# Language-model tower: projection weights issued behind the token rows and folded by GpSimd, tile 0's token bias from the split bias rows

### Which function is being tuned?

```python
logits = b
for k in range(order):                      # order 4, vocab 1024
    logits = logits + Wt[k][x[..., k]]
h = logits
h = h + attn(layernorm(h))                  # h @ Win.T + bin, 4 layers, @ Wout.T + bout
h = h + ffn(layernorm(h))                   # int8-like gate, up, down
```

### What was edited?

SyncE issues the projection weights `win` directly behind the token row numbers; `ident` goes to ScalarE's queue. GpSimd folds `win` in three halving additions between the gathers of tile 0 and those of tile 1. The token part of the bias rows is a transfer of its own with its own semaphore, ahead of the rest. Tile 0's token bias comes from these rows, between its second and third context, with `win_total` behind it; the float row, its load and its product are gone. `bin_all` has a semaphore of its own, awaited where it is read. The wait for the remaining bias rows stands ahead of `mlp_biases(0, 0)`.

```diff
@@ block.sync
             sp.dma_start(tok_rows[:, :], d["tok_rows"]).then_inc(s("loaded_ids"), 16)
-            sp.dma_start(ident[:, :], d["ident"]).then_inc(s("loaded_ident"), 16)
+            sp.dma_start(win[:, :, :], d["win"]).then_inc(s("loaded_win"), 16)
             sp.dma_start(lnl[:, :], d["lnl"]).then_inc(s("loaded_lnl"), 16)
-            sp.dma_start(bin_all[:, :], spread_rows("bin", C)).then_inc(s("loaded_win"), 16)
-            sp.dma_start(win[:, :, :], d["win"]).then_inc(s("loaded_win"), 16)
+            sp.dma_start(bin_all[:, :], spread_rows("bin", C)).then_inc(s("loaded_bin"), 16)
 
             sp.wait_ge(s("spread_split"), 1)
             sp.wait_ge(s("zeros_ready"), 2)
             for n in range(BIAS_PARTS):
-                sp.dma_start(bias_rows[n:n + 1, :], spread_parts[:, n, :]).then_inc(s("bias_moved"), 16)
+                sp.dma_start(bias_rows[n:n + 1, TOK_PART * SPREAD:], spread_parts[TOK_PART:, n, :])\
+                    .then_inc(s("tok_moved"), 16)
+            for n in range(BIAS_PARTS):
+                sp.dma_start(bias_rows[n:n + 1, 0:TOK_PART * SPREAD], spread_parts[0:TOK_PART, n, :])\
+                    .then_inc(s("bias_moved"), 16)
@@ block.gpsimd
+            def fold_win():
+
+                pool.wait_ge(s("loaded_win"), 16)
+                src, n = win, KV // 2
+                for step in range(3):
+                    if step:
+                        pool.wait_ge(s("fold_step"), step)
+                    g.tensor_tensor(win_folds[:, 0:n, :], src[:, 0:n, :], src[:, n:2 * n, :], ALU.add)\
+                        .then_inc(s("fold_step"), 1)
+                    src, n = win_folds, n // 2
...
             for k in range(ORDER):
                 gather(0, k)
+            fold_win()
             for k in range(ORDER):
                 pool.wait_ge(gathered[0][k], 16)
                 gather(1, k)
@@ block.scalar
             act.dma_start(cols[:, :, :], d["cols"]).then_inc(s("loaded_cols"), 16)
+            act.dma_start(ident[:, :], d["ident"]).then_inc(s("loaded_ident"), 16)
             act.dma_start(spread[:, 0, :], d["rows"]).then_inc(s("loaded_spread"), 16)
-            act.dma_start(tok_row[:, :], d["rows"].rearrange("a b -> (a b)")[ROW_TOK:ROW_END]
-                          .rearrange("(a n) -> a n", a=1)).then_inc(s("loaded_row"), 16)
@@ block.tensor
             def tok_bias(t):
-                pe.wait_ge(s("bias_moved"), 16 * BIAS_PARTS)
+                pe.wait_ge(s("tok_moved"), 16 * BIAS_PARTS)
...
             def win_total():
 
-                pe.wait_ge(s("folded"), 1)
-                t_.matmul(psum[:, BANK_SUMS, 0:C], minus_ones[:, :], win_folded[:, :], start=True, stop=True)\
+                pe.wait_ge(s("fold_step"), 3)
+                t_.matmul(psum[:, BANK_SUMS, 0:C], minus_ones[:, :], win_folds[:, 0, :], start=True, stop=True)\
                     .then_inc(s("win_summed"), 1)
...
-            tok_float_bias(0)
...
-            context(0, 0)
+            context(0, 0, start=True)
             context(0, 1)
+            tok_bias(0)
+            win_total()
             context(0, 2, stop=True)
-            win_total()
...
-            pe.wait_ge(s("loaded_win"), 32)
+            pe.wait_ge(s("loaded_win"), 16)
...
             pe.wait_ge(s("summed", 1), 2)
+            pe.wait_ge(s("bias_moved"), 16 * BIAS_PARTS)
             mlp_biases(0, 0)
@@ block.vector
-            def fold_win():
-                dve.wait_ge(s("loaded_win"), 32)
-                v.tensor_reduce(win_folded[:, :], win[:, :, :].rearrange("p k c -> p c k"), mybir.AxisListType.X,
-                                ALU.add).then_inc(s("folded"), 1)
...
                 dve.wait_ge(s("centred", t), 1)
+                dve.wait_ge(s("loaded_bin"), 16)
                 dve.wait_ge(s("ln_rstd", t), LN_EMBED + 1)
...
             v.memset(minus_ones[:, :], -1.0).then_inc(s("consts_ready"), 1)
-            v.memset(ones_row[:, :], 1.0).then_inc(s("ones_ready"), 1)
...
             for level in range(DOUBLINGS - 1):
-                if level == DOUBLINGS - 2:
-                    fold_win()
                 double_products(level)
                 double_sums(level)
```

More of the change, by code:

```diff
@@ L50, in tower_kernel @@
     SPREAD = ROW_END // P
+    TOK_PART = ROW_TOK // SPREAD
     DOUBLINGS = P.bit_length() - 1
@@ L82, in tower_kernel @@
         spread = sb("spread", [P, 2, SPREAD])
-        tok_row = sb("tok_row", [1, V])
-        ones_row = sb("ones_row", [1, P])
-        win_folded = sb("win_folded", [P, C])
+        win_folds = sb("win_folds", [P, KV // 2, C])
         bin_all = sb("bin_all", [P, C])
@@ L173, in half @@
             return x[:, h * HALF:(h + 1) * HALF]
-        once = """loaded_ids loaded_row loaded_cols loaded_ident loaded_spread loaded_win loaded_wout loaded_lnl
+        once = """loaded_ids loaded_cols loaded_ident loaded_spread loaded_win loaded_wout loaded_lnl
         loaded_ffn loaded_wg loaded_wu loaded_wd consts_ready zeros_ready const_pool prep_step root_step
-        size_ready radius_ready diag_ready spread_split bias_moved ones_ready folded rot_ready win_summed
+        size_ready radius_ready diag_ready spread_split tok_moved bias_moved loaded_bin fold_step rot_ready win_summed
         sums_copied lnw_turned lnw_copied carry_ready carry_step""".split()
@@ L470, in tok_bias @@
                     t_.matmul(psum[:, PAIR_FIRST[t] + h, :], bias_ones[:, :], bias_rows[:, at:at + HALF], start=False,
[L471 to L477, removed]
                               stop=False, skip_group_check=True)
```

### What does the profiler show before the change?

How to read it: one execution, slowest core, us unless ns; L and a number is a source line. 1 busy time by engine, 2 the same in 40 slices (tenths; PEclk the granted TensorE clock), 3 DMA queues, 4 the chain that set the end, 5 groups by cost and what they waited for, 6 DMA issues and landing times.

```text
span 110.3 us, 1505 instructions; the slowest of 8 cores (109.0 to 110.3 us)
## 1 busy us (share of the span) xinstructions
PE 86.9 (79%) x487; PEld 59.9 (54%) x493; DVE 84.0 (76%) x295; ACT 37.5 (34%) x79; POOL 31.6 (29%) x51
## 2 busy tenths in 40 slices
PE   0299999988966968799999999999865967657520
PEld 0129745933856948688878787877422224322200
DVE  6789997989984579576967696708399996989791
ACT  1357301300401213121221404040747998743300
POOL 4572443321023247424152332301206000000530
PEclk9999999999996799999999999999999599999997
DMA  2489999976998989999999940000000000000054
GB/s 34 49 265 230 288 318 281 279 192 163 265 325 245 243 97 235 145 157 175 160 172 172 160 98 9 0 0 0 0 0 0 0 0 0 0 0 9 0 203 177
DMA packets 5770, 14.20 MB, mean 129 GB/s; under 512 B 1537, under 2 KB 1793, under 8 KB 5378
## 3 DMA queue, kind: packets, MB, share of 16 engines
q0 software_dynamic: 1584, 7.34, 30.7%
q1 hardware_dynamic: 3888, 6.72, 24.5%
q10 hardware_dynamic: 290, 0.04, 0.3%
HBM read 16.17 MB, written 1.05 MB: 156 GB/s over the span
## 4 chain that ended last, share of the span: by engine, by line
PE 48%; DVE 30%; ACT 8%; POOL 4%; issue 4%; DMA 3%; ACTq 1%; DVEq 0%
PE psum L571 9%; PE psum L584 7%; PE psum L530 6%; PE psum L484 5%; PE psum L548 4%; PE psum L627 4%; PE psum L477 3%; POOL rs L265 3%; DMA tok_row<-in_rows 3%; DVE st_row L895 2%; DVE mv L900 2%; ACT part L413 2%; PE psum L671 2%; DVE n L905 2%; ACT q_t L419 2%
## 5 line engine op out<-in xcount | busy, mean ns | idle before, releaser
L265 POOL TENSOR_TENSOR rs<-mv,half_exp 128x1 f32<-128x1 f32 x22 | 13.4, 618 | 37.6 <-DVE mv L900 37.6
L530 PE MATMUL psum<-rdiag,n 128*128 128x128 f32 x36 | 8.4, 335 | 4.1 <-DVE rdiag L911 3.8
L343 ACT COPY z<-psum 128x128 f32<-128x128 f32 x8 | 2.1, 267 | 24.9 <-PE psum L530 24.9
L571 PE MATMUL psum<-z,w 128*128 128x128 f32 x64 | 10.0, 304 | 0.4 <-ACT z L343 0.4
L584 PE MATMUL psum<-w,hid 128*128 128x128 f32 x64 | 10.2, 287 | 0.0
L256 POOL DMA_INDIRECT part<-in_tok_table,tok_rows x8 | 7.9, 982 | 8.0 <-DMA part<-in_tok_table,tok_rows 5.2
L484 PE MATMUL psum<-part,ident 128*128 128x512 f32 x20 | 9.6, 621 | 0.0
L571 PEld LDWEIGHTS psum<-z,w 128*128 128x128 f32 x64 | 8.6, 209 | 1.6 <-ACT z L343 1.5
L530 PEld LDWEIGHTS psum<-rdiag,n 128*128 128x128 f32 x36 | 5.8, 203 | 6.6 <-DVE rdiag L911 6.0
L584 PEld LDWEIGHTS psum<-w,hid 128*128 128x128 f32 x64 | 8.4, 194 | 1.4 <-ACT hid L348 1.3
L895 DVE BATCH_NORM_STATS2 st_row<-psum 128x6 f32<-128x128 f32 x16 | 4.7, 296 | 4.1 <-PE psum L584 2.1
(11 more groups left out here) (161 smaller groups left out, 193.8 us busy)
## 6 DMA issues: line engine op xcount, KB each, us to landing
w<-in_w SPq DMA_DIRECT2D x8, 256.0 KB, 6.1
wg<-in_wg POOLq DMA_DIRECT2D x1, 1024.0 KB, 13.6
wu<-in_wu POOLq DMA_DIRECT2D x1, 1024.0 KB, 18.4
wd<-in_wd POOLq DMA_DIRECT2D x1, 1024.0 KB, 24.1
out<-part SPq DMA_DIRECT2D x4, 256.0 KB, 2.2
win<-in_win SPq DMA_DIRECT2D x1, 512.0 KB
wout<-in_wout SPq DMA_DIRECT2D x1, 512.0 KB, 8.4
inv_g<-in_inv_gate SPq DMA_DIRECT2D x1, 512.0 KB, 9.2
```

Source lines behind the costliest of these rows:

```text
L265: g.tensor_tensor(rs[:, t, :], mv[:, t, 1:2], half_exp[:, 0:1], ALU.pow).then_inc(s("ln_rstd", t), 1)
L530: return t_.matmul(psum[:, bank, 0:P], src[:, t, :], rdiag[:, t, :], start=False, stop=True, skip_group_check=True)
L571: last = t_.matmul(psum[:, BANK_W1 + k // 2, k % 2 * P:(k % 2 + 1) * P], w1[:, l, k * P:(k + 1) * P], z[:, t, :], start=False, stop=True, ...
```

### How fast was the old version?

| what | value |
|---|---|
| time, median of 3 runs | 113.41 us (112.86 to 113.59) |
| the profiled execution's own time | 112.41 us |
| its span in the profile (slowest core, core 2) | 110.3 us |
| spans of the 8 cores | 109.0 to 110.3 us |
| busy: TensorE products | 86.9 us (79%) |
| busy: VectorE | 84.0 us (76%) |
| busy: ScalarE | 37.5 us (34%) |
| busy: GpSimd | 31.6 us (29%) |
| DMA | 14.20 MB, 129 GB/s mean over the span |

### What was expected?

TensorE's queue was taken as the bound: unbroken work falls from 13.55 to 10.9 us, starts at about 6.1 us and ends at about 17.1 us, 1.2 us earlier, the rest moving along; 112.2 us, range 111.1 to 113.6 us.

### Faster or slower?

Slower: a run takes 8.1% more time than it did.

| what | before | after |
|---|---|---|
| time, median | 113.5 us (112.86 to 113.88, 4 runs) | 122.43 us (122.02 to 123.12, 4 runs) |
| ratio | | 1.0815, 95% interval 1.0752 to 1.0878 |
| the profiled execution's own time | 112.41 us | 122.02 us |
| its span (slowest core, core 2 in both) | 110.3 us | 120.2 us |
| spans of the 8 cores | 109.0 to 110.3 us | 114.2 to 120.2 us |

The kernel is 8% slower, and a range of 111.1 to 113.6 us was forecast. Every core is slower by 4 us or more, and the cores now differ by 6 us, where they differed by 1.3.

A forecast was written before the change was run, and what follows sets the result against it.

The forecast's parts named there:

- GpSimd's fold: Additions on GpSimd: about 2.6 us, finished before TensorE asks for the result, delaying tile 1's gathers only within their slack.
- the sum of TensorE's work: TensorE's queue ahead of the first embedding sum: unbroken work falls from 13.55 to 10.9 us, ending 1.2 us earlier.
- the 10.9 us: TensorE's unbroken work after the change, running from about 6.1 us to about 17.1 us.
- the two bias products: bf16 products on TensorE ahead of the last context product, at most 0.38 us each, with the 3.75 us taken out.
- VectorE's lost reduction was hidden: Claim that the reduction VectorE no longer does was hidden before; no size given.
- 6.1 us: Start of TensorE's work, which needs lnl: issued at about 3.0 us, with 2.98 us to land.
- The clock: Strongest way to slower: context products stay at the slow rate some five passes more, ending about 0.9 us later; 114.3 us.
- The last gather should land near 15.3 us: Tile 0's last gather, landed by 16.70 us before, estimated near 15.3 us because the weights leave 1.4 us earlier.
- the 3.75 us of float product: Float bias product at the head of TensorE's unbroken work, 3.75 us that the change takes out.

### Why was the prediction wrong?

The forecast was 112.2 us, from TensorE's work alone, with the first embedding sum 1.2 us earlier. Measured were 122.43 us against 113.5 us.

**The main cause.** The first embedding sum, on which the whole tower hangs, starts 2 to 4 us later (19.1 to 21.8 us, before 16.8 to 17.9 us), because both of its inputs come late, each on its own. The token part of the bias rows (three small transfers, which bring tile 0's token bias from the split tile into three rows) keeps TensorE waiting: with load order and fold put back, so that only the token part was left of the change, the kernel still took 118.72 us against 113.35 us. And VectorE's tables, which precede the sum in its queue, end late, because the bias rows land later and GpSimd's fold holds VectorE up: with only the float row put back it took 117.29 us against 112.92 us. In the profiled execution of the changed kernel VectorE was the later one on six cores, the slowest among them, and TensorE on two. The two losses, 5.4 and 4.4 us, add up to 9.8 us; the change cost 8.9 us. That is no proof that they add: a sum waits for the later of its inputs, and more than half of the slowest core's loss lies behind it.

**The step that failed** is the sum of TensorE's work: it took the 10.9 us as unbroken, and it let the first sum hang on TensorE alone. It priced the two bias products at 0.38 us each and gave no time at all to the split and the transfers that they now wait for. In the changed kernel the bias product began between 15.1 and 18.0 us, on six of eight cores right after a wait for the transfer. And where TensorE was in time, VectorE was not: on the slowest core TensorE was through at 17.9 us, 0.4 us earlier than before, and the sum came 4.2 us later.

The missing price stood in the trace of the kernel before. There the bias rows were needed only near 24 us, so no wait shows when they land, but the packets do. The three transfers were issued from 6.42 to 8.23 us on core 2; SyncE's queue moved nothing between 8 and 10 us and 432 packets between 10 and 17 us. Here are its rows for the windows 10 to 11, 14 to 15 and 16 to 17 us (columns: packets, MB, share of the 16 DMA engines):

```profile
q1 hardware_dynamic: 11, 0.00, 0.8%
q1 hardware_dynamic: 97, 0.01, 7.5%
q1 hardware_dynamic: 1, 0.00, 0.1%
```

A product that waits for such a transfer comes near 16 us; with the 2.55 us that TensorE then needed behind the wait (15.37 to 17.92 us on the slowest core after), TensorE would end near 18.6 us by estimate, no earlier than the 18.31 us of before.

**Why that transfer is slow** is shown in part. With 32 instead of 29 partitions in it, and nothing else changed, the kernel took 118.71 us instead of 122.43 us; with order and fold put back as well 115.54 us instead of 118.72 us, and the latest bias product came at 16.3 us instead of 20.2 us. The Trainium skill (DMA: Bandwidth & Descriptors, Why a DMA increments its semaphore by 16 and not by 1) says that a transfer is spread over the largest number of engines, up to 16, that divides the outermost size of both its sides; by that 29 rows go through one engine, the other 99 through eleven, and 32 and 96 through sixteen. The traces agree, if each engine ends its share of a transfer with one small packet: with order and fold put back, SyncE's queue moved these packets, MB and share in the kernel with 29 rows and in the one with 32:

```profile
q1 hardware_dynamic: 3876, 6.72, 21.9%
q1 hardware_dynamic: 3936, 6.72, 22.2%
```

The bytes are the same and the packets 60 more, all of them under 512 bytes; 3 x (16 + 16) less 3 x (1 + 11) is 60. What is left is the time until the first of these packets moves: on core 2 about 4 to 5.5 us after the issue began, with 32 rows, in the kernel before and with 29 rows, beside gathers that keep the DMA engines over 90% busy. That part was not taken apart.

**"VectorE's lost reduction was hidden"** was true, and the wrong question. Before, VectorE finished its tables at 17.07 us, 0.48 us ahead of TensorE, with the 1.90 us reduction among them. On the slowest core after, the bias rows cost it 2.0 us (first cast at 7.22 instead of 5.24 us), the held-up cast 1.7 us, gaps 2.6 us, and some stretched small operations the rest; the reduction gave back 1.9 us. VectorE was ready 4.7 us later than before, and the sum came 4.2 us later. That moving loads forward can push others back stood in the diff: the 64 KB of `ident` now went ahead of the bias rows in ScalarE's queue, beside the 512 KB of weights. With both put back the first cast came at 4.9 to 5.8 us again; which of the two it was, no run separates. The forecast followed only `lnl`, and that landed at 7.17 us rather than 6.1 us. Even this near miss is partly luck: `lnl` was issued at 1.63 us and not at 3.0 us, as the weights' issue took 0.42 us and not 1.87 us, and then took 5.5 us to land and not 2.98 us.

**GpSimd's fold** took 2.62 us as forecast and was finished at 11.4 us, long before TensorE asked for it. The forecast looked only at who waits for it, not at whom it holds up. On six cores a cast of 0.18 us took 0.74 to 1.90 us beside the additions, and on cores 3 and 7 a product of two SBUF tiles took 1.74 and 1.78 us instead of 0.16 us. Core 3:

```profile
8.38 1.74 DVE L821 TENSOR_TENSOR tiny<-tiny 128x4 f32<-128x4 f32 x1
8.82 1.28 POOL L291 TENSOR_TENSOR win_folds<-win 128x512 f32<-128x512 f32 x1
10.16 0.16 DVE L822 TENSOR_TENSOR tiny<-tiny 128x4 f32<-128x4 f32 x1
```

With the additions left out the same cast took 0.18 to 0.41 us. The Trainium skill (SBUF — State Buffer, Who interferes with whom) says that a VectorE instruction with two SBUF inputs, or a cast in a two-port mode, and a GpSimd instruction that reads SBUF exclude each other for the whole instruction; the trace agrees at the end of the hold, VectorE resuming within 0.1 us of the addition's end, but in these records VectorE's instruction begins some 0.5 us ahead of the addition that holds it up. Alone the fold is the smaller part: leaving it out won 1.1 us.

**The clock** was named as the danger, at 114.3 us, but at the wrong place. The context products themselves ran fast from the start (eight records in 3.7 us). The clock fell behind them, when TensorE had nothing to do: on the slowest core it was granted 0.55 from 22.5 to 29 us after 4.6 us of idling, where it was 1.00 before, and the projection took 3.75 instead of 2.02 us. That is 1.7 us of that core's loss. A later stretch of some 3.5 us at 0.50, between 36 and 46 us, is found on all eight cores; before, two had one, at 34 to 38 us. The cores of this one execution can be compared: from the first sum to VectorE's last operation cores 0 and 4, whose clock didn't fall near the sum, took 0.3 us less and 0.7 us more than before, and cores 1, 2, 3 and 6, whose clock fell there, 2.5 to 4.1 us more. So the clock is likely to be the greater part of what was lost behind the sum. No run took its share away by itself, so how much of the 8.9 us it makes is not settled.

**"The last gather should land near 15.3 us"** was optimistic too: on the slowest core the next gather, issued on that landing, went out at 16.29 instead of 16.70 us. And the 3.75 us of float product were never worth as much: with order and fold back and 32 rows, TensorE was on core 2 through with the norm weights by 8.5 us, then waited for the first gather until 10.6 us, and the first sum started at 17.44 us, where it had started at 17.55 us.

### What carries over to other kernels?

Before a path is made to depend on a transfer that nobody waited for so far, find out when it lands amid the traffic of that stage; its issue time and its size in bytes say little, its row count can be worth microseconds, and its packets stand in the trace even where no engine waits for them. A point where two engines meet moves earlier only if both do: here VectorE was ready less than half a microsecond ahead of TensorE, so anything that made VectorE later undid what TensorE was spared. When work goes to an idle engine, look also at whom it shuts out while it runs.

### What did the runs show that was not expected?

- Three transfers of about 2 KB each, issued from 6.07 to 8.66 us, had not landed before 19.5 us on one core, beside gathers of 4 KB rows; in the same kernel with 32 rows they were there by 16.3 us on all cores.
- In the changed kernel and two others that had both the early weights and GpSimd's fold, VectorE showed gaps of 0.2 to 1.25 us between its small table operations on some of cores 0 to 3 and on none of cores 4 to 7, 2.6 us in all on the slowest. Without the fold, with it on VectorE, or with GpSimd's fold and the load order of before, they were absent but for one of 0.18 us. What they wait for is not known.
- The cores of one execution, which had the same work and spans within 1.3 us of each other before, spread over 6 us once a late small transfer stood on the path, and the slowest of them sets the time.
- The end of the kernel got longer too, though the change touches nothing there. From VectorE's last operation to the end of the span it was 2.4 to 2.9 us on the eight cores before and 3.9 to 4.1 us after; on the slowest core SyncE's last wait for the stores was 2.8 us instead of 1.7 us. With the load order alone put back it stayed at 3.9 to 4.1 us, with the additions left out it was 3.5 to 3.7 us, and with the fold back on VectorE 2.5 to 2.9 us. That is 1.0 to 1.6 us of each core's loss; its cause is open.
- The granted clock reads 1.00 from the start of the trace, but that isn't the rate of the first products: the 16 that turn the norm weights took 3.75 us at 7.17 us after, as long as the 16 of the projection, of the same shape, at 0.50, which had taken 2.02 us at 1.00 before.
